# Decoder of two layers on one core: outer products from single rows in the feed-forward, maxima rows by two transfers a batch in the cross-attention

## The chip, the core and the metric

One NeuronCore of a Trainium2 chip runs the whole program once per execution. The metric is the device time of one execution in microseconds; the median of several runs counts. The engines are TensorE (PE), VectorE (DVE), ScalarE (ACT), GpSimd (POOL) and SyncE (SP), which here issues all transfers. PE writes its products to PSUM, which has eight banks of 512 fp32 words on each of 128 partitions.

## The reference, cut to what matters

Eight sequences of 256 tokens with 128 features pass through six sublayers, each followed by a residual add and a layer norm: a Mamba block, an mLSTM, a feed-forward, a retention block, a cross-attention and a mixture of experts. Two of them are touched. In the feed-forward (input `x` of 8 x 256 x 128, hidden width 512) each batch has weights of its own:

```python
lt = x[:, 1:17, :]
even, odd = lt[:, ::2, :], lt[:, 1::2, :]
m1 = (even[:, :4, :, None] * odd[:, :4, None, :]).reshape(B, H, D)
m2 = (even[:, 4:, :, None] * odd[:, 4:, None, :]).reshape(B, D, H)
h = einsum('bsd,hd->bsh', x, W1) + scale * einsum('bsd,bhd->bsh', x, m1) + b1
h = gelu(h)
out = einsum('bsh,oh->bso', h, W2) + scale * einsum('bsh,boh->bso', h, m2) + b2
```

So W1 and W2 of a batch get four outer products each, of pairs of token rows of that batch, times `scale`. The cross-attention has 16 heads of 8 features, 256 queries and 256 keys a batch: `softmax(q k / sqrt(8)) v`, with projections before and behind.

## The kernel before, in words

Every sublayer is a class with one method per engine; each engine runs the methods of the six classes one after the other, and semaphores order the engines. A batch's 256 tokens are two tiles of 128. `x_done[n]` counts the batches that sublayer n has finished.

**SP.** `program` (line 2488 on) issues, ahead of each sublayer's own transfers, the weights of the next sublayer into the memory of the sublayer before it, and waits for that one to finish all eight batches (`x_done[n - 2]`, line 2494). So ahead of the feed-forward's transfers stand the retention's weights, which wait for all batches of the mLSTM; ahead of the first rows of maxima stand the experts' weights.

**Feed-forward (`Ffn`, line 1086).** `sp` (line 1111) fetches the 16 token rows of all batches with four transfers to four partitions. `pool` scales the odd rows and spreads each even row out to a block row of 512 columns with zeros (`rows`, lines 1131 to 1137), two batches ahead, and adds the bias to the residual (line 1143). `pe` first turns all eight batches (`Turned`, line 574; ACT copies them to `xT`, line 588), then goes through the batches: `hidden(b)` (line 1176, 4 matmuls of 256 columns), `outer(b + 1)` (lines 1168 and 1169, two matmuls of 4 rows by 512 columns), `result(b - 1)` (line 1186, 8 matmuls of 128 columns). An fp32 matmul runs as two passes and shows as two instructions. PSUM banks 0 to 3 serve even batches and 4 to 7 odd ones: outer products, outer products, hidden halves; the result goes into the first hidden bank, so `hidden(b + 1)` waits for DVE's add of the result of batch b - 1. `dve` adds the outer products to W1 and W2 (lines 1218 and 1222), adds the result to the residual (line 1227), measures and applies the layer norm (lines 131, 136, 156). `act` applies the Gelu (line 1209). The middle batches are a hardware loop of two batches a turn.

**Cross-attention (`CrossAttention`, line 1735).** A batch is eight steps, each with a pair of heads. At step N PE computes the scores for the exponent (`exp_pair`, line 2040), the scores for the maxima 14 steps ahead (`max_pair`, line 2018), and the product with the values of two steps before (line 2057). DVE reduces each pair's scores to maxima (line 2202), ACT takes the exponents (line 2142). The scores share three pairs of banks in rotation, in an order that `uses_of_banks` (line 1723) lists. When the eight steps of maxima of batch b + 1 are done, POOL splits them into three bf16 parts (`split_max`, lines 1953 to 1956), PE turns them into rows at step `A_TURN` = 4 of batch b (line 2026), ACT copies the 48 rows (line 2133), and SP sends them into three extra rows of the query stack `QS` for each half of the heads (`maxima_in`, line 1890): 2 halves x 3 parts = six transfers of eight rows. The first `exp_pair` of a batch waits for them (`m_in`). Behind the rows of batch b + 1 SP fetches the stacks of batch b + 4 (line 1867). At step 3 DVE divides the mixed values of the batch before (lines 2209 and 2211), which PE turns at step 3 (`turn_mixed`, line 2067); at step 7 it adds the projected result and measures the layer norm.

Of the kernel before, what the change touches and what calls it, by code (L numbers as in the profile page):

```python
# [21 lines left out]
B = 8  # L22
# [1060 lines left out]
F_BLOCKS = F_HID // P  # L1083


class Ffn(Sublayer):
    def __init__(self, env, w, index):
# [3 lines left out]
        self.rows = sb("f_rows", [F_PAIRS, 4, B, P])  # L1091
        self.odd = sb("f_odd", [F_PAIRS, PAIR, 2, P])
        self.e1 = sb("f_e1", [F_PAIRS, PAIR, F_PAIRS, P])
        self.e2 = sb("f_e2", [F_PAIRS, PAIR, F_BLOCKS, P])
# [7 lines left out]
        self.rows_set = sem("f_rows_set")  # L1102
# [8 lines left out]
    def sp(self, sp):  # L1111
        env = self.env
        sp.wait_ge(env.x_done[self.index - 1], B)
        for kind, first in enumerate((1, 2, 9, 10)):
            sp.dma_start(self.rows[:, kind, :, :], env.X[first:first + 7:2, 0::NT, :]).then_inc(self.rows_in, 16)

    def pool(self, pool):
        env, w = self.env, self.w
        pool.memset(self.xb[:, :, :, :], 0.0).then_inc(self.y_done, PAIR)
        pool.memset(self.odd[:, :, :, :], 0.0).then_inc(self.delta_up, PAIR)  # L1120
        pool.memset(self.e1[:, :, :, :], 0.0).then_inc(self.w_sum, 2 * PAIR)
        pool.wait_ge(self.rows_in, 64)
        pool.wait_ge(self.delta_up, PAIR)
        pool.wait_ge(self.w_sum, 2 * PAIR)
        blk = w("blk")[0:F_PAIRS]

        def rows(b, p):
            row = lambda kind: self.rows[:, kind:kind + 1, bass.ds(b, 1), :].rearrange("p k a c -> p (k a c)")
            pool.wait_ge(self.delta_up, b + 1)
            for n in range(2):  # L1130
                pool.tensor_tensor(self.odd[:, p, n, :], row(2 * n + 1),
                                   w("scale")[0:F_PAIRS].broadcast_to([F_PAIRS, P]), ALU.mult)
            pool.tensor_tensor(self.e1[:, p, :, :], row(0).unsqueeze(1).broadcast_to([F_PAIRS, F_PAIRS, P]),
                               blk.unsqueeze(2).broadcast_to([F_PAIRS, F_PAIRS, P]), ALU.mult)
            ev = row(2).rearrange("p (q r) -> p r q", r=F_BLOCKS)
            shape = [F_PAIRS, F_BLOCKS, F_PAIRS, P // F_PAIRS]
            pool.tensor_tensor(
                self.e2[:, p, :, :].rearrange("p r (i q) -> p r i q", i=F_PAIRS), ev.unsqueeze(2).broadcast_to(shape),
                blk.unsqueeze(1).unsqueeze(3).broadcast_to(shape), ALU.mult).then_inc(self.rows_set, 1)

        def bias(b, p):
            pool.wait_ge(self.y_done, b + 1)
            pool.tensor_tensor(self.xb[:, p, :, :], env.X[:, bass.ds(b * NT, NT), :],
                               w("b2").unsqueeze(1).broadcast_to([P, NT, P]), ALU.add).then_inc(self.xb_done, 1)

        def element(b, p, first, last):
            if not (isinstance(b, int) and b >= B - PAIR):
                rows(b + PAIR, p)
            if not first:
                self.tail.root_pool(pool, b - 1, 1 - p)  # L1150
            if not last:
                bias(b + 1, 1 - p)

        rows(0, 0)
        rows(1, 1)
        bias(0, 0)
        elements(pool, element)
        self.tail.root_pool(pool, B - 1, 1)

    def pe(self, pe):  # L1160
        env, w, PS = self.env, self.w, self.env.ps
        self.turned.pe(pe)
# [27 lines left out]
        def element(b, p, first, last):  # L1190
            hidden(b, p)
            if not last:
                outer(b + 1, 1 - p)
# [1443 lines left out]
```

## Time and profile before

| what | us |
|---|---|
| median of 3 runs | 748.71 (748.63 to 752.01) |
| the profiled execution | 750.57 |
| its span | 748.8 |
| PE, DVE, ACT, POOL busy | 598.0, 406.7, 276.5, 219.6 |
| mean granted PE clock, as a share of 2.4 GHz | 0.843 |
| feed-forward, from the mLSTM's last batch to its own last | 248.75 to 322.74 |
| cross-attention, first exponent scores to its end | 483.34 to about 594 |

Times in the rows are microseconds from the start of the span. A row of the timeline merges neighbouring instructions of one line ("x8"); in brackets stands the idle time of the engine ahead of it and what ended that. PEld is the weight load of PE, SPq a transfer's issue on SP. In a row of a stretch each engine has its busy time, then the granted clock (1.00 is 2.4 GHz, 0.50 is 1.2 GHz), the share of the DMA engines and GB/s. The ends of matmuls are modelled: a duration has some 0.1 us of tail that the next instruction overlaps.

### The profile page before, as it was taken

The numbers are of one execution on the slowest core, as the hardware profiler recorded it, in microseconds if no ns is written. First come the engines' busy times: TensorE is split into PE (matmuls) and PEld (weight loads), VectorE is DVE, ScalarE is ACT, GpSimd is POOL, SyncE is SP. The second block draws the span as 40 slices with busy tenths as digits, with TensorE's granted clock in tenths as the row PEclk, the third lists the DMA queues.
The fourth block names the chain that finished last, engine by engine and source line by source line (L and its number), as shares of the span: only waits on it lengthen the run. The fifth ranks groups of instructions, "written<-read, shape, count | busy, mean of one in ns | idle before, by whom it ended". The sixth has DMA issues, their size and how long they took to land. (4 is left out here: it accounts for less than half of the span.)

```text
span 748.8 us, 14961 instructions
## 1 busy us (share of the span) xinstructions
PE 598.0 (80%) x5824; PEld 432.0 (58%) x5824; DVE 406.7 (54%) x1084; ACT 276.5 (37%) x598; POOL 219.6 (29%) x376
## 2 busy tenths in 40 slices
PE   5899997729985288958999495388998859999993
PEld 5687876415553156626887381133333548999992
DVE  2457667161877025553556466678883133556555
ACT  0332222231442223333444143166777413444441
POOL 1022332512353546462344251012234200011111
PEclk9999999575976579967999586599899757999997
DMA  9100000100000200001012505724300000000001
GB/s 323 44 1 1 0 1 1 33 0 22 3 3 2 71 0 0 1 22 44 3 46 84 88 1 147 231 45 72 62 4 3 1 1 0 1 1 1 0 1 56
DMA packets 25711, 26.57 MB, mean 35 GB/s; under 512 B 1584, under 2 KB 23344, under 8 KB 25008
## 3 DMA queue, kind: packets, MB, share of 16 engines
q1 hardware_dynamic: 25648, 25.69, 12.7%
q8 instruction: 44, 0.72, 0.4%
q14 instruction: 19, 0.16, 0.1%
HBM read 17.89 MB, written 7.54 MB: 34 GB/s over the span
## 5 line engine op out<-in xcount | busy, mean ns | idle before, releaser
L2202 DVE TENSOR_REDUCE arena<-ps 128x4 f32<-128x1024 f32 x64 | 76.7, 1220 | 19.5 <-PE ps L2018 18.9
L2357 ACT ACTIVATE arena<-ps,arena 128x256 f32<-128x256 f32 x128 | 53.7, 470 | 66.1 <-PE ps L2315 66.1
L2142 ACT ACTIVATE arena<-ps 128x1024 f32<-128x1024 f32 x64 | 64.7, 1023 | 33.2 <-PE ps L2040 32.2
L2325 PEld LDWEIGHTS ps<-arena 128*128 128x128 f32 x512 | 67.1, 192 | 3.3
L148 POOL TENSOR_TENSOR arena<-arena,w 128x2 f32<-128x2 f32 x48 | 9.4, 196 | 202.5 <-DVE arena L136 202.3
L2315 PE MATMUL ps<-xT,arena 128*128 128x256 f32 (+1 forms) x256 | 68.2, 392 | 0.0
L2325 PE MATMUL ps<-arena 128*128 128x128 f32 x512 | 67.2, 275 | 0.0
L2427 DVE SCALAR_TENSOR_TENSOR arena<-ps,arena 128x128 f32<-128x128 f32 (+1 forms) x128 | 39.1, 345 | 46.4 <-PE ps L2325 44.8
L317 PE MATMUL ps<-xT,arena 128*128 128x256 f32 (+3 forms) x256 | 61.0, 399 | 1.1 <-ACT arena L412 1.1
L317 PEld LDWEIGHTS ps<-xT,arena 128*128 128x128 f32 x256 | 50.9, 202 | 8.5 <-ACT arena L412 1.5
L2315 PEld LDWEIGHTS ps<-xT,arena 128*128 128x128 f32 x256 | 45.6, 198 | 4.3 <-issue 0.2
L156 POOL TENSOR_SCALAR X<-arena 128x128 f32<-128x128 f32 x48 | 37.7, 794 | 28.8 <-ACT arena L143 27.2
L2057 PE MATMUL ps<-arena 128*32 128x256 f32 x512 | 42.7, 408 | 0.3 <-ACT arena L2142 0.3
L2040 PE MATMUL ps<-arena 51*128 51x256 bf16 x256 | 26.9, 291 | 15.9 <-DMA arena<-arena 15.3
L2018 PE MATMUL ps<-arena 48*128 48x256 bf16 x256 | 29.5, 319 | 10.6 <-DVE arena L2202 6.7
L150 POOL TENSOR_TENSOR arena<-arena,w 128x2 f32<-128x2 f32 x48 | 33.5, 697 | 3.9 <-POOL arena L148 0.2
L412 ACT ACTIVATE arena<-ps,arena 128x256 f32<-128x256 f32 x32 | 15.0, 473 | 41.8 <-PE ps L317 41.8
L2040 PEld LDWEIGHTS ps<-arena 51*128 51x128 bf16 x256 | 7.6, 96 | 39.4 <-DMA arena<-arena 17.2
L581 PE MATMUL ps<-w,X 128*128 128x128 f32 x80 | 19.0, 374 | 13.8 <-ACT xT L588 8.6
L131 DVE BATCH_NORM_STATS2 arena<-arena 128x6 f32<-128x128 f32 (+1 forms) x112 | 27.1, 284 | 4.4 <-POOL arena L728 2.2
L1209 ACT ACTIVATE arena<-ps,arena 128x256 f32<-128x256 f32 x32 | 12.5, 474 | 45.7 <-PE ps L1176 45.7
L1218 DVE TENSOR_TENSOR arena<-arena,ps 128x512 f32<-128x512 f32 x8 | 5.5, 687 | 40.2 <-PE ps L1169 40.2
(305 smaller groups left out, 1198.0 us busy)
## 6 DMA issues: line engine op xcount, KB each, us to landing
arena<-a_stacks SPq DMA_DIRECT2D x32, 192.0 KB, 4.6
a_stacks<-arena SPq DMA_DIRECT2D x8, 384.0 KB, 2.8
arena<-in_w SPq DMA_DIRECT2D x1, 2260.0 KB, 10.3
a_stacks<-arena SPq DMA_DIRECT2D x8, 256.0 KB, 2.9
arena<-in_w SPq DMA_DIRECT2D x1, 1221.0 KB, 7.2
xT<-in_xT SPq DMA_DIRECT2D x1, 1024.0 KB, 6.8
arena<-in_taps SPq DMA_DIRECT2D x1, 1024.0 KB, 8.8
ctxT<-in_ctxT SPq DMA_DIRECT2D x1, 1024.0 KB, 13.4
```

Source lines behind the costliest of these rows:

```text
L150: pool.tensor_tensor(self.rstd[:, p, :], self.lnv[:, p, :], self.env.w0("minus_half"), ALU.pow).then_inc(self.rooted, 1)
L156: ins = dve.tensor_scalar(out(k), y[:, k, :], self.mv[:, p, k, 0:1], self.rstd[:, p, k:k + 1], ALU.subtract, ALU.mult)
L317: ins = pe.matmul(out[:, late:], self.taps[:, tap, j * P:(j + 1) * P], env.xT[:, b * T:(b + 1) * T - late], start=(late == 0), stop=(tap = ...
L2018: ins = pe.matmul(PS[:, k + i, c * T:(c + 1) * T], self.QS[self.place(i), slot, r, c * P:(c + 1) * P], self.KS[self.place(i), slot, r, :], ...
L2040: ins = pe.matmul(PS[:, k + i, c * T:(c + 1) * T], self.KS[rows(i), slot, r, c * P:(c + 1) * P], self.QS[rows(i), slot, r, :], start=True, ...
L2057: ins = pe.matmul(PS[A_COLS * m:A_COLS * (m + 1), misc(b), f * T:(f + 1) * T], self.V[:, b % PAIR, c, A_QUAD * f + m, A_COLS * j:A_COLS * ...
L2142: act.activation(self.E[:, Q % 2, 2 * (r % 2):2 * (r % 2) + 2, :, :], PS[:, k:k + 2, :].rearrange("p i (c t) -> p i c t", c=NT), ACT.Exp, ...
L2202: dve.tensor_reduce(mx[:, :, :, r], PS[:, k:k + 2, :].rearrange("p i (c k) -> p i c k", c=NT), AX.X, ALU.max).then_inc(self.mx_done, 1)
L2315: ins = pe.matmul(PS[:, e % 2, j * T:(j + 1) * T], w("W1")[:, c:c + P], x, start=True, stop=True)
L2325: ins = pe.matmul(PS[:, 2 + e % E_BANKS, k * P:(k + 1) * P], self.h[:, e % 4, j, k * P:(k + 1) * P], w("W2")[:, c:c + P], start=(j == 0), ...
L2357: ins = act.activation(self.h[:, n % 4, j, :], PS[:, n % 2, j * T:(j + 1) * T], ACT.Relu, bias=w("b1")[:, c:c + 1])
L2427: ins = dve.scalar_tensor_tensor(out=acc[:, k, :], in0=PS[:, 2 + e % E_BANKS, k * P:(k + 1) * P], scalar=gate[:, k, e:e + 1], in1=acc[:, k ...
```

## The change

In the feed-forward:
- The token rows go to partitions 0, 32, 64 and 96, by four transfers for each group of two batches, each group as soon as its two batches are finished and the group before has landed. POOL's spreading, its scaling and the zeroed buffers are gone.
- Each outer product is a matmul of one row by 128 columns, four side by side on rows 0, 32, 64 and 96 of the array, each into a bank of its own (0 to 3; W1's in the first 128 columns, W2's in the next). These banks serve every batch, so the outer products of a batch wait for both weight sums of the batch before. The hidden layer and the turned batch use banks 4 to 7.
- DVE multiplies by the scale in the same instruction that adds the weights (scalar_tensor_tensor). W2's sum writes and reads W2 in steps of 128 words.
- A batch is turned between the others (`turn(b + 1)` behind `hidden(b)`), not all ahead; the Gelu's table is loaded ahead; the loops are written out.

In the cross-attention:
- The parts of the maxima lie so that the 24 rows of a half follow one another; SP sends each half with one transfer of 24 rows to three partitions.
- `A_TURN` is 3: PE turns and ACT copies the maxima of the next batch at step 3.

```diff
 class Ffn(Sublayer):
+    OUTER_BANK, H_BANK = 0, 4
...
     def sp(self, sp):
         env = self.env
-        sp.wait_ge(env.x_done[self.index - 1], B)
-        for kind, first in enumerate((1, 2, 9, 10)):
-            sp.dma_start(self.rows[:, kind, :, :], env.X[first:first + 7:2, 0::NT, :]).then_inc(self.rows_in, 16)
+        for g in range(B // F_GROUP):
+            b = F_GROUP * g
+            sp.wait_ge(env.x_done[self.index - 1], b + F_GROUP)
+            for kind, first in enumerate((1, 2, 9, 10)):
+                sp.dma_start(self.rows[0:P:P // F_PAIRS, kind, b:b + F_GROUP, :],
+                             env.X[first:first + 7:2, NT * b:NT * (b + F_GROUP):NT, :]).then_inc(self.rows_in, 16)
+            sp.wait_ge(self.rows_in, 64 * (g + 1))
...
+        def turn(b):
+            pe.wait_ge(env.x_done[self.index - 1], b + 1)
+            if b >= PAIR:
+                pe.wait_ge(self.h_act, b - 1)
+            for k in range(NT):
+                ins = pe.transpose(PS[:, self.H_BANK + 2 * (b % PAIR) + 1, k * P:(k + 1) * P], env.X[:, b * NT + k, :], env.ident)
+            ins.then_inc(self.turned.up, 1)
+
+        def outer(b):
+            pe.wait_ge(self.rows_in, 64 * (b // F_GROUP + 1))
+            if b:
+                pe.wait_ge(self.w_sum, 2 * b)
+            for m in range(2):
+                for i in range(F_PAIRS):
+                    row = slice(32 * i, 32 * i + 1)
+                    ins = pe.matmul(PS[:, self.OUTER_BANK + i, m * P:(m + 1) * P], self.rows[row, 2 * m + 1, b, :],
+                                    self.rows[row, 2 * m, b, :], start=True, stop=True)
+            ins.then_inc(self.delta_up, 1)
...
+        turn(0)
+        outer(0)
+        for b in range(B):
+            hidden(b)
+            if b + 1 < B:
+                turn(b + 1)
+                outer(b + 1)
+            if b:
+                result(b - 1)
+        result(B - 1)
...
+        def add_w2(b):
+            blocks = lambda a: a.rearrange("p (r i q) -> p i q r", r=F_BLOCKS, i=F_PAIRS)
+            dve.scalar_tensor_tensor(out=blocks(self.W2[:, b % PAIR, :]),
+                                     in0=outer(1).rearrange("p i (q r) -> p i q r", r=F_BLOCKS), scalar=scale,
+                                     in1=blocks(w("W2")), op0=ALU.mult, op1=ALU.add).then_inc(self.w_sum, 1)
...
+        add_w1(0)
+        add_w2(0)
+        for b in range(B):
+            if b + 1 < B:
+                add_w1(b + 1)
+            if b >= 2:
+                norm(b - 2)
+            if b:
+                add(b - 1)
+            if b + 1 < B:
+                add_w2(b + 1)
...
-A_TURN = 4
+A_TURN = 3
...
             for i in range(2):
-                for s in range(A_SPLIT):
-                    row = 64 * i + A_ROWS + s
-                    first = s * A_HEADS + i * A_STACKS
-                    sp.dma_start(self.QS[row:row + 1, b % A_SLOTS, :, :],
-                                 self.mrow[first:first + A_STACKS, b % PAIR, :]).then_inc(self.m_in, 16)
+                row, n = 64 * i + A_ROWS, A_SPLIT * A_STACKS
+                sp.dma_start(self.QS[row:row + A_SPLIT, b % A_SLOTS, :, :],
+                             self.mrow[n * i:n * (i + 1), b % PAIR, :]).then_inc(self.m_in, 16)
```

## Rows read from the trace of the kernel before

**Rows 1.** Busy time by engine in two batches of the cross-attention (stretch, length, engines, clock).
```profile
523.38:538.35 14.97, 14.16 (x142) 5.49 (x142) 10.82 (x11) 9.29 (x11) 3.88 (x10) 0.78 0.23 33
538.35:550.90 12.55, 11.64 (x140) 4.62 (x140) 11.41 (x15) 9.23 (x11) 4.52 (x11) 1.00 0.37 66
```
**Rows 2.** Timeline of DVE in the cross-attention's batch 4: start, length, line.
```profile
542.89 1.23 DVE L2202 TENSOR_REDUCE arena<-ps 128x4 f32<-128x1024 f32 x1 [0.17 <-PE ps L2018]
544.04 0.36 DVE L2209 RECIPROCAL arena<-ps 128x32 f32<-128x32 f32 x1
...
546.48 1.23 DVE L2202 TENSOR_REDUCE arena<-ps 128x4 f32<-128x1024 f32 x1 [0.49 <-PE ps L2018]
547.96 2.52 DVE L2202 TENSOR_REDUCE arena<-ps 128x4 f32<-128x1024 f32 x2 [0.26 <-PE ps L2018]
```
**Rows 3.** Timeline of PE: first exponent scores of batches 0, 1, 3, 5, 7.
```profile
483.34 0.61 PE L2040 MATMUL ps<-arena 51*128 51x256 bf16 x4 [7.30 <-DMA arena<-arena]
...
496.48 0.39 PE L2040 MATMUL ps<-arena 51*128 51x256 bf16 x4 [1.74 <-DMA arena<-arena]
...
523.38 0.61 PE L2040 MATMUL ps<-arena 51*128 51x256 bf16 x4 [2.25 <-DMA arena<-arena]
...
550.91 0.39 PE L2040 MATMUL ps<-arena 51*128 51x256 bf16 x4 [0.48 <-DMA arena<-arena]
...
575.19 0.39 PE L2040 MATMUL ps<-arena 51*128 51x256 bf16 x4 [2.08 <-DMA arena<-arena]
```
**Rows 4.** Timeline of SP: the experts' weights, and a regular batch's rows of maxima.
```profile
471.53 0.69 SPq L2495 DMA_DIRECT2D arena<-in_w  x1
...
545.68 4.05 SPq L1896 DMA_DIRECT2D arena<-arena  x6
```
**Rows 5.** Timeline at the start of the feed-forward.
```profile
248.78 0.36 SPq L2495 DMA_DIRECT2D arena<-in_w  x1
...
256.68 0.74 POOL L1131 TENSOR_TENSOR arena<-arena 4x128 f32<-4x128 f32 x2 [6.12 <-DMA arena<-X]
...
259.75 2.04 PE L1168 MATMUL ps<-arena 4*128 4x512 f32 x2 [8.66 <-issue]
```
**Rows 6.** Timeline of the feed-forward's batches 3, 4 and 7.
```profile
285.41 1.99 PE L1176 MATMUL ps<-xT,arena 128*128 x8 [0.70 <-DVE arena L1227]
...
287.33 1.12 PE L1168 MATMUL ps<-arena 4*128 4x512 f32 x2
...
289.24 2.05 PE L1186 MATMUL ps<-arena 128*128 128x128 f32 x16
...
292.00 1.99 PE L1176 MATMUL ps<-xT,arena 128*128 x8 [0.71 <-DVE arena L1227]
...
292.64 0.65 DVE L1222 TENSOR_TENSOR arena<-arena,ps 128x512 f32<-128x512 f32 x1
...
311.37 1.99 PE L1176 MATMUL ps<-xT,arena 128*128 128x256 f32 x8 [0.51 <-DVE arena L1227]
```
**Rows 7.** Busy time by engine in two stretches of the feed-forward.
```profile
270.50:274.20 3.70, 3.61 (x9) 2.47 (x9) 0.54 (x1) 0.00 (x0) 2.28 (x3) 0.54 0.00 0
...
285.40:292.00 6.60, 5.88 (x29) 3.97 (x29) 3.61 (x10) 2.85 (x5) 4.55 (x7) 1.00 0.00 0
```
**Rows 8.** Timeline of PE in the mLSTM: 32-row passes and what follows them.
```profile
227.66 0.67 PE L788 MATMUL ps<-arena,ctxT 32*64 32x128 f32 x16
228.25 0.95 PE L849 MATMUL ps<-arena,ctok 128*128 128x408 f32 x2
```
**Rows 9.** Groups by line: out<-in, shapes, count, then busy us and mean ns.
```profile
L2187 DVE SCALAR_TENSOR_TENSOR xT<-ps,arena 128x512 f32<-128x512 f32 x4 | 3.0, 749 | 1.5 <-ACT arena L2122 1.5
...
L1137 POOL TENSOR_TENSOR arena<-arena 4x512 f32<-4x512 f32 x8 | 10.2, 1272 | 0.0
...
L1133 POOL TENSOR_TENSOR arena<-arena 4x512 f32<-4x512 f32 x8 | 8.3, 1032 | 0.0
```
**Rows 10.** Transfers: size and us from issue to landing.
```profile
arena<-in_w SPq DMA_DIRECT2D x1, 2260.0 KB, 10.3
```

## What the change does to the time: a prediction

> **What bounds the kernel now.** I read the busy times by stretch first, then the PE, DVE and SP rows of the two stages that the diff touches, and last single instructions that resemble the new ones. The two stages are independent of each other in time (the feed-forward runs from about 249 to 323 us, the cross-attention batches from 483 to 594), so their gains add.
>
> Cross-attention: in a regular batch DVE is busy 11.41 of 12.55 us [rows 1]. That is the floor. The rest is a few short waits of DVE for PE, 0.17, 0.49 and 0.26 us, together 0.92 [rows 2], which return in every regular batch. PE begins each batch with the exponent scores, and these wait for the rows of maxima: 7.30 us in the first batch, 1.74 in the second, 2.25 in the fourth, 2.08 in the last, and 0.48 in the regular ones [rows 3]. In the fourth batch the wait is followed by the lower clock: its 14.97 us have a mean granted clock of 0.78 against 1.00 [rows 1], 2.42 us more than a regular batch. What ends these waits is SP, which needs 4.05 us to issue six transfers, 0.68 each [rows 4]; the turn of the maxima that feeds it comes four steps ahead of the batch's end.
>
> Feed-forward: nothing runs on PE until 259.75, because the rows of the outer products are fetched by SP after the next stage's weights (issued at 248.78), land at 256.68, and are then spread out by POOL for 3 us [rows 5]. From the third batch on PE is the bound: 285.41, 292.00 and 311.37 are the starts of the hidden layer of batches 3, 4 and 7, so a batch costs 6.49 us in the mean [rows 6]. The first of these, 6.59 us, is made of hidden 1.92, outer products 1.91, result 2.05 (16 passes of 128 columns, 0.128 each) and 0.71 for the add on DVE that must free the bank. In it DVE is busy 3.61 of 6.60 us, ACT 2.85, POOL 4.55 [rows 7].
>
> **Feed-forward, step by step.**
> *Start.* Nothing in the diff lets SP fetch earlier: the new per-group waits for finished batches lie behind the weights' transfer, and that waits for all eight batches. The first group still lands behind those weights. POOL's spreading (256.68 to 259.75, 3.07 us) is gone; PE takes the rows itself. With a quarter of the bytes ahead of it the first group may land somewhat sooner; I take 0.3 off for that, 256.4 (an estimate; nothing rests on it). Outer products of one batch are now 8 matmuls, 16 passes, of 128 columns in four groups of 32 rows, each group with a bank of its own. The nearest rows are the 32-row passes of 128 columns of line 788: 16 passes take 0.59 us from their start to the next instruction's at the full clock [rows 8]. The lower clock doubles it to 1.2, as the old pair's rows do (2.04 in the first batch, 1.12 later [rows 5, 6]). So outer(0) ends at 257.6. `add_w1(0)` is a scalar_tensor_tensor over 512 columns of PSUM: 0.75 [rows 9] and 0.1 of hand-over, 258.4. hidden(0) at the lower clock is twice 1.9, 262.2. turn(1), now between the batches, is 4 passes of 128 columns, 0.5, here twice that; outer(1) 1.2, 264.4; `add_w1(1)` 265.3. hidden(1) costs 2 or 4 us by the clock; before, that batch saw a stretch at 0.54 [rows 7], so I take 3: 268.3. turn(2) and outer(2) 1.1, result(0) 2.05, add 0.7: hidden(2) begins at 272.2.
>
> *Cycle.* outer products 1.91 become 0.59, and a turn of 0.5, which used to stand ahead of the stage under the wait for the rows, now stands in every batch: 6.49 - 1.91 + 0.59 + 0.5 = 5.67. So hidden(3) begins at 277.9 instead of 285.41, a gain of 7.5, and the four batches from there to hidden(7) gain 0.82 each: 3.3. Were the clock low to the end of result(0), hidden(1), turn(2), outer(2) and result(0) would take 4.1 more; were it full from 262 on, 2.1 less. The end behind hidden(7) keeps its order and its length. The outer banks are no longer doubled, so outer(b+2) newly waits for `add_w2(b+1)`, and result(b) is queued behind it on PE. DVE goes from the end of a result (289.24 + 2.05) through add and moments to `add_w2`, whose old form ends at 293.29 [rows 6]: 2.0 us, 2.1 with the new form. PE comes to that wait after 0.7 + 1.9 + 0.5 = 3.1. It is free by 1.0 us. ACT's copy of a turned batch lies in its idle time, as 2.85 of 6.60 leave room. POOL loses four operations a batch. SP now waits for each group before the next; a group takes four issues of 0.68 and 1.8 of landing (549.1 to 550.91 in the rows of the maxima, [rows 3, 4]), 4.5 us, and serves two batches of 5.7. Its later work, the next weights, waits for the whole stage anyway.
>
> Sum of the stage: 7.5 + 3.3 = 10.8, bounds 6.7 and 12.9.
>
> **Cross-attention, step by step.**
> Two issues in place of six save 4 x 0.68 = 2.7 us from turned rows to the last issue, and the turn at step 3 instead of 4 comes about one step, 1.6 us, sooner; the chain has 4.3 us more room. The trace shows no transfer of 24 runs into three partitions. By its 8-run neighbours it costs nothing more to issue, and a landing of 1 us more would still fit; so every wait but the first is gone: 1.74 in batch 1, 2.08 in batch 7, and in batch 3 1.77 beyond the regular 0.48 with the 2.42 us of the lower clock behind it.
> The Trainium skill says in "DMA: Bandwidth & Descriptors", section "Why a DMA increments its semaphore by 16 and not by 1", that a copy runs on the largest number of engines up to 16 that divides the slowest dimension of both sides: three here (24 and 3) where the old ones had eight. No row of before shows such a copy; by that rule the first batch's rows would trail the weights no less than now, its 1.1 below would fall to 0, and the sum would be 21.8 instead of 22.9.
> *First batch.* Its rows queue behind the experts' weights, issued at 471.53 and landing 10.3 us later at 481.83 [rows 4, 10]. PE starts at 483.34. The shorter issue cannot pull it ahead of these weights; I take 482.2, a gain of 1.1 (0 if the rows trail as long as now, 2.7 if the queue does not hold them).
> *Regular batches.* DVE runs through PE's wait of 0.48 (it has the add and the moments then), so that wait alone is worth nothing; what counts is DVE's own 0.92. The 0.49 is the turn's doing: the turn takes a place in the rotation of three bank pairs, so the next maximum's scores wait until DVE has finished the one before. At step 3 the division of the batch before stands right there on DVE, two instructions of which the first takes 0.36 [rows 2], and covers it. In exchange the division waits for PE's `turn_mixed`, which is now behind the turn: I take 0.3 for that, an estimate. So 0.6 of 0.92 is gained, in five batches 3.0; bounds 0 and 0.92 each. POOL's split of the maxima, which the turn waits for, starts when DVE has done the step-1 maximum, two steps ahead; I count nothing for it.
> Sum: 1.1 + 1.74 + 2.08 + 1.77 + 2.42 + 3.0 = 12.1; bounds 8.0 and 15.3.
>
> **The whole.** 10.8 + 12.1 = 22.9. The profiled execution took 750.57 us (its span 748.8 and 1.8 around it): 727.7. It lies 1.86 above the median of 748.71, and no row says where; I take a quarter of that off, 727.2, and leave the rest in the lower end.
>
> **Rivals.**
> *The outer products do not run side by side* (16 passes of 128 columns in turn, 2.05 as in the result, twice that at the lower clock). Then every cycle costs 1.46 more, seven times 10.2, and the first two at the lower clock as much again, 2.9; 10.8 - 13.1 leaves the stage 2.3 longer: 750.57 - 12.1 + 2.3 = 740.8. For it: no row has a single-row operand. Against: line 788's 16 passes in 0.59. Chance 0.10.
> *The cross-attention keeps its regular cycle*: the DVE bubbles come back elsewhere, and the slow transfer of batch 3 (its cause is not in the rows) hits another place with its clock drop. It gains 12.1 - 3.0 - 4.2 = 4.9: 735.0. For it: DVE at 11.41 of 12.55 leaves little. Chance 0.16.
> *Slower: `add_w2` becomes the bound.* It reads and writes W2 in steps of 512 bytes, in runs of 4 in the PSUM operand. From 1.8 us on (0.75 and the 1.0 free) it holds outer(b+2), and with it result and hidden; each us beyond costs seven times, and with 22.9 won elsewhere the sign turns at 5.1 us, seven times the row of 0.75. At 7 us the kernel takes 727.7 + 7 x 5.2 = 764. For it: POOL's product with a step of 16 bytes costs 1.27 against 1.03 without [rows 9]. Against: that is a quarter, not a factor; by it `add_w2` is 0.93 and hidden. Chance 0.04. The Trainium skill, "SBUF — State Buffer", section "Door 1: The DMA port swizzle", says that SBUF has lines of 16 bytes and that each access to a new line pays a penalty, without a price; every element of `add_w2` is such an access; no row of before shows it on DVE.
> *The change does not take effect on the path* (the feed-forward's PE stays at the lower clock, some 11 us a batch with all passes doubled, for as many batches as it takes to spend the 22.9 us, four): about the old time, 748. Chance 0.04.
>
> **Chances.** Forecast 0.66, 722 to 736 on its own bounds (gains of 28.2 to 14.7 off 750.57). The range takes in the second rival and the median's offset: 720.5 to 738; the serial outer products stay out. About 0.5% (3.7 us) is what a measurement can tell from none. Faster 0.66 + 0.16 + 0.10 = 0.92, same 0.04, slower 0.04.
>
> **What would show it.** The first outer product on PE at about 256.4 and hidden(2) near 272; hidden starts 5.7 apart with 16 outer passes in some 0.6; `add_w2` under 1.8 us and no wait of PE for it. In the cross-attention two issues of 0.7 per batch, PE's wait for maxima gone in all batches but the first, the first near 482.2, regular batches at 12.0 with DVE the bound, and no low clock in batch 3. Wrong would make it: serial outer passes, an `add_w2` of several us, or a 24-run transfer that takes over 5 us to land.

## The result and the profile after

The changed kernel takes 719.91 us (median of 4 runs, 715.43 to 721.50) against 750.36 (4 runs, 748.63 to 753.39): ratio 0.958, 95% interval 0.952 to 0.964. The forecast was 727.2 (720.5 to 738): right in its sign and in the two stages that carry the gain, too small, and 0.6 us outside the range. The profiled execution took 719.95, its span is 718.2: 30.6 us less than the span before. Between marks that both traces have, they went here:

| stretch | before | after | gain | forecast |
|---|---|---|---|---|
| issue of the retention's weights to its first moments (feed-forward) | 75.25 | 58.61 | 16.6 | 10.8 |
| from there to the issue of the experts' weights (retention) | 147.50 | 144.56 | 2.9 | 0 |
| from there to the first exponent scores | 11.81 | 9.97 | 1.8 | 1.1 |
| these to the experts' first sort (cross-attention) | 119.24 | 110.48 | 8.8 | 11.0 |
| the rest | 395.0 | 394.6 | 0.4 | 0 |

Feed-forward after, timeline of PE (start, length, line; in brackets the idle time and what ended it), to be held against [rows 5, 6]:

```profile
254.63 1.24 PE L1155 MATMUL ps<-arena 1*128 1x128 f32 x16 [14.76 <-DMA arena<-X]
256.94 3.60 PE L1166 MATMUL ps<-xT,arena 128*128 128x256 f32 x8 [1.07 <-DVE arena L1223]
...
262.38 1.97 PE L1166 MATMUL ps<-xT,arena 128*128 128x256 f32 x8 [0.96 <-DVE arena L1223]
...
267.76 1.97 PE L1166 MATMUL ps<-xT,arena 128*128 128x256 f32 x8 [0.56 <-issue]
...
273.14 1.97 PE L1166 MATMUL ps<-xT,arena 128*128 128x256 f32 x8 [0.56 <-issue]
274.94 0.38 PE L1145 MATMUL ps<-w,X 128*128 128x128 f32 x2
275.25 0.73 PE L1155 MATMUL ps<-arena 1*128 1x128 f32 x16
275.91 2.05 PE L1177 MATMUL ps<-arena 128*128 128x128 f32 x16
278.52 1.96 PE L1166 MATMUL ps<-xT,arena 128*128 128x256 f32 x8 [0.56 <-issue]
```

The starts of the lines 273.14 to 278.52 give the cycle: hidden 1.80, turn 0.31, outer products 0.66, result 2.05, add 0.56, in all 5.38 where 6.49 stood. DVE in the same batch, its wait for PE and the strided weight sum:

```profile
272.62 0.42 DVE L1236 TENSOR_TENSOR arena<-arena,ps 128x256 f32<-128x256 f32 x1 [0.69 <-PE ps L1177]
...
273.83 1.08 DVE L1228 SCALAR_TENSOR_TENSOR arena<-ps,arena 128x512 f32<-128x512 f32 x1
```

It ends at 274.91; the outer products that wait for it start at 275.25.

Cross-attention after, PE: starts of batches 0, 1, 4, 5, 6 and 7 (compare [rows 3]), and the last turn of maxima:

```profile
461.83 0.61 PE L2046 MATMUL ps<-arena 51*128 51x256 bf16 x4 [6.00 <-DMA arena<-arena]
...
473.30 0.39 PE L2046 MATMUL ps<-arena 51*128 51x256 bf16 x4
...
509.94 0.39 PE L2046 MATMUL ps<-arena 51*128 51x256 bf16 x4
...
522.18 0.39 PE L2046 MATMUL ps<-arena 51*128 51x256 bf16 x4
...
534.43 0.39 PE L2046 MATMUL ps<-arena 51*128 51x256 bf16 x4
...
539.50 0.27 PE L2032 MATMUL ps<-identb,arena 128*48 128x128 bf16 x2 [1.22 <-POOL arena L1962]
...
545.44 0.39 PE L2046 MATMUL ps<-arena 51*128 51x256 bf16 x4
```

No batch but the first waits for the rows of maxima. A regular batch takes 12.25 (509.94 to 522.18), not 12.0. Batch 6 has a new wait: the turn, now at step 3, stands 1.22 us for POOL's split. DVE in a regular batch:

```profile
516.46 0.36 DVE L2215 RECIPROCAL arena<-ps 128x32 f32<-128x32 f32 x1 [0.63 <-PE ps L2073]
...
519.79 2.52 DVE L2208 TENSOR_REDUCE arena<-ps 128x4 f32<-128x1024 f32 x2 [0.25 <-PE ps L2024]
```

The 0.17 and 0.49 of [rows 2] are gone; 0.63 for `turn_mixed` is new.

### The profile page after: what moved, and what is told of

It reads as the page before. It is cut to its first block and busy times, and to the rows that moved or that the text cites. A ratio compares the mean times of both kernels' runs of the same rounds, so it can differ in the third digit from the quotient of the medians.

```text
span 718.2 us, 14997 instructions
## 1 busy us (share of the span) xinstructions
PE 575.0 (80%) x5920; PEld 425.1 (59%) x5920; DVE 406.7 (57%) x1084; ACT 272.7 (38%) x595; POOL 194.2 (27%) x341
## 5 line engine op out<-in xcount | busy, mean ns | idle before, releaser
L2208 DVE TENSOR_REDUCE arena<-ps 128x4 f32<-128x1024 f32 x64 | 75.0, 1216 | 9.6 <-PE ps L2024 9.1
L2363 ACT ACTIVATE arena<-ps,arena 128x256 f32<-128x256 f32 x128 | 53.6, 470 | 66.1 <-PE ps L2321 66.1
L412 ACT ACTIVATE arena<-ps,arena 128x256 f32<-128x256 f32 x32 | 15.0, 473 | 41.8 <-PE ps L317 41.7
L1634 DVE TENSOR_TENSOR arena<-ps,arena 128x1024 f32<-128x1024 f32 x16 | 19.5, 1217 | 10.2 <-PE ps L1463 10.2
L2024 PEld LDWEIGHTS ps<-arena 48*128 48x128 bf16 x256 | 10.1, 101 | 24.7 <-DVE arena L2208 9.9
L517 DVE SCALAR_TENSOR_TENSOR arena<-arena,ps 128x256 f32<-128x256 f32 x16 | 7.0, 477 | 30.4 <-PE ps L360 30.4
```

Source lines behind the costliest of these rows:

```text
L2024: ins = pe.matmul(PS[:, k + i, c * T:(c + 1) * T], self.QS[self.place(i), slot, r, c * P:(c + 1) * P], self.KS[self.place(i), slot, r, :], ...
L2208: dve.tensor_reduce(mx[:, :, :, r], PS[:, k:k + 2, :].rearrange("p i (c k) -> p i c k", c=NT), AX.X, ALU.max).then_inc(self.mx_done, 1)
L2363: ins = act.activation(self.h[:, n % 4, j, :], PS[:, n % 2, j * T:(j + 1) * T], ACT.Relu, bias=w("b1")[:, c:c + 1])
```

## The experiments

In kernels that change one thing, stages are compared by the marks of the table above: a single execution differs from the next by several us, mostly with the time that PE spends at the lower clock. The mLSTM, which no edit but that of SP's order touches, takes 98.3 us from the issue of one weights to the next in four of the profiled executions, with 32 to 36 us of it at the lower clock, and 105.2 to 105.4 in nine others, with 56 to 64. So the totals of single executions (those without a ratio) decide nothing here.

**Each edit alone.** The kernel before with the new `Ffn` only, and with the new cross-attention only.

> The kernel before with the feed-forward's edit alone. The profiles show the feed-forward 16.7 us shorter after the change (last batch of the mLSTM to its own end, 74.0 to 57.3) and the untouched retention 2.9 shorter (from its first moments to the issue of the experts' weights, 147.5 to 144.6). Theory A: the retention's 2.9 follow from the feed-forward's earlier end, by the clock that PE is granted at the retention's end. Then this kernel shows both, 750.4 - 16.7 - 2.9 = 730.8 us, and its cross-attention keeps the old batch starts (waits of 1.7, 2.2 and 2.1 us, regular batches 12.55). Theory B: the 2.9 belong to the cross-attention's edit or to the single execution; then the retention takes 147.5 and the kernel 733.7.

> The kernel before with the cross-attention's edit alone. After the change the first batch starts 1.8 us sooner behind the experts' weights and the first seven batches take 83.6 instead of 91.9, so 10.1 us. Theory A (the retention's gain belongs to the feed-forward's shift): retention 147.5 as before, the kernel 750.4 - 10.1 - 0.8 behind the stage = 739.5 us. Theory B: the retention takes 144.6 here too, the kernel 736.6. By both, regular batches of 12.25.

Measured: 726.09 us, ratio 0.974 (0.969 to 0.978), and 742.75, ratio 0.994 (0.990 to 0.997). The feed-forward brings 22 us of the 30, the cross-attention 6; theory A's times, 730.8 and 739.5, are missed by 4.7 and 3.3. The retention took 144.3 with the first and 147.5 with the second, as theory A has it; the next kernel speaks against its reason. Not expected: with the feed-forward's edit alone, PE's waits at the batch starts are

```profile
476.24 0.39 PE L2048 MATMUL ps<-arena 51*128 51x256 bf16 x4 [1.18 <-DMA arena<-arena]
...
501.37 0.39 PE L2048 MATMUL ps<-arena 51*128 51x256 bf16 x4 [0.48 <-DMA arena<-arena]
513.93 0.39 PE L2048 MATMUL ps<-arena 51*128 51x256 bf16 x4 [0.48 <-DMA arena<-arena]
...
550.78 0.39 PE L2048 MATMUL ps<-arena 51*128 51x256 bf16 x4 [2.08 <-DMA arena<-arena]
```

Batch 3 (501.37) has neither the 2.25 us nor the low clock, though nothing of the cross-attention was changed.

**The kernel before once more**, unchanged.

> The kernel before, unchanged, profiled once more. It separates what belongs to the kernel from what belongs to one execution. Theory A: the slow rows of batch 3 (wait of 2.25 us and 2.4 us of lower clock behind it) and the drop of the clock in the feed-forward's second hidden layer were chance of the one execution: here batch 3 takes 12.56 us, and the feed-forward differs from 74.0 by some us. Theory B: they belong to the kernel, and return: batch 2 of 14.3 us, batch 3 of 15.0, feed-forward 74.0. By both the waits of 1 to 2 us of batches 1 and 7 and regular batches of 12.55 return.

Measured: 744.27 us in this execution. Batch 3 is slow again, as theory B has it (its 74.0 for the feed-forward did not return, 79.2):

```profile
520.02 0.61 PE L2040 MATMUL ps<-arena 51*128 51x256 bf16 x4 [2.35 <-DMA arena<-arena]
534.66 0.39 PE L2040 MATMUL ps<-arena 51*128 51x256 bf16 x4 [0.48 <-DMA arena<-arena]
```

The retention, though, took 144.23: its 2.9 us are a matter of the execution and no part of the change. So is much of the feed-forward's start. From the issue of the retention's weights to that of the next ones the old feed-forward took 73.98, 79.21, 76.84 and 77.78 in four executions (the last with the added waits of the next kernel), the new one 57.38, 62.40, 58.11, 57.33 and 57.72 in five: 76.95 and 58.59 in the mean. The profiled execution from which I forecast was the fastest of the four.

**Instruction load moved.** The view of the DMA queues, for 520 to 524 us of the kernel before and for 498 to 502 of the kernel with the new feed-forward alone (queue, packets, MB, share), around the landing of batch 3's rows:

```profile
q1 hardware_dynamic: 922, 0.45, 61.7%
q8 instruction: 1, 0.02, 1.4%
q14 instruction: 1, 0.01, 1.3%
```

```profile
q1 hardware_dynamic: 315, 0.14, 12.6%
q8 instruction: 1, 0.02, 1.4%
```

In the kernel before two loads run here, the first from 521.1, 0.7 us behind the issue of the last row; in the other the one load runs at 498.7, ahead of that issue. The second window lies 1.8 us earlier against the last issue, so the rows of q1, mostly the stacks of a later batch, are not to be compared; the four us from 499.8, which match, hold 1026 packets of q1 and no load. So I put waits that are already fulfilled into PE's program, where PE is idle:

```diff
         pe.wait_ge(self.turned.ready, self.turned.all)
+        for _ in range(96):
+            pe.wait_ge(env.x_done[self.index - 1], B)
```

> The kernel before with 96 waits that are already fulfilled added to PE's program ahead of the feed-forward's outer products, where PE stands idle for 8.7 us; nothing else. In both profiles of the kernel before two transfers of instructions run at the moment at which the rows of batch 3 land late (wait 2.25 and 2.35 us); in the other kernels they run elsewhere, and no batch has such a wait. Theory A: PE's instruction load delays the rows; 96 more instructions shift it by about 4 us, and batch 3 waits 0.5 us as its neighbours do, batches 2 and 3 take 12.6 instead of 14.4 and 14.7, the kernel gains 4 us or shows the slow wait in another batch. Theory B: the load of another engine's instructions, or something else that is fixed in the program, delays them: batch 3 is as slow as before (wait over 2 us).

Measured: 746.57 us; the starts of batches 1, 2 and 3:

```profile
491.76 0.41 PE L2042 MATMUL ps<-arena 51*128 51x256 bf16 x4 [3.03 <-DMA arena<-arena]
507.24 0.39 PE L2042 MATMUL ps<-arena 51*128 51x256 bf16 x4 [2.06 <-DMA arena<-arena]
520.92 0.39 PE L2042 MATMUL ps<-arena 51*128 51x256 bf16 x4 [0.48 <-DMA arena<-arena]
```

Theory A: batch 3 is free, and the slow rows now stand in batches 1 and 2. Instruction loads begin at 489.3 and 505.0, 0.4 and 0.5 us behind the issue of the last row; ahead of batch 3 one begins at 518.2, before that issue. That moving the program's instructions moves the late rows is shown, by one execution with the added waits against two without.

The single packets of the trace narrow the step. Each of the six transfers moves eight packets of 512 bytes, and each of these is followed by one update of the semaphore. In batch 3 of the kernel before seven of the last eight updates came at 521.42 to 521.54, the eighth at 523.33. The load is one packet of 16 KB, from 521.08 to 521.98, and a single update packet follows it at 522.02. Batch 3 of the second execution and batches 1 and 2 with the added waits show the same: seven in time, the eighth 1.6 to 1.9 us behind them, and a single update packet 0.04 to 0.05 us behind the end of the load. After the change a transfer of 24 rows meets a shorter load (505.13 to 505.44): 16 of its packets run before 505.1, the last eight from 505.44 on. So part of a transfer stands until the load is through; that both lie on one DMA engine fits, but the records name none. Why the semaphore counts only 1.2 to 1.35 us behind that packet, where 0.3 is usual, is open. Not every such load holds a row: with the feed-forward's edit alone one began at 488.2, 0.6 behind the last issue, and batch 2's rows were in time.

**The two parts of the cross-attention's edit.** Two long transfers with the turn at step 4 (`A_TURN = 4`), and six short ones with the turn at step 3:

```diff
-                sp.dma_start(self.QS[row:row + A_SPLIT, b % A_SLOTS, :, :],
-                             self.mrow[n * i:n * (i + 1), b % PAIR, :]).then_inc(self.m_in, 16)
+                for s in range(A_SPLIT):
+                    row = 64 * i + A_ROWS + s
+                    first = (A_SPLIT * i + s) * A_STACKS
+                    sp.dma_start(self.QS[row:row + 1, b % A_SLOTS, :, :],
+                                 self.mrow[first:first + A_STACKS, b % PAIR, :]).then_inc(self.m_in, 16)
```

> The changed kernel with the turn of the maxima at step 4 again, so with the two long transfers alone. Theory A: the shorter issue (1.5 instead of 4.05 us) alone takes away the waits of batches 1 and 7; the earlier turn brings only the 0.3 us of a regular batch (12.25 against 12.55), and costs in batch 6, where it waits 1.22 us for POOL's split. Then regular batches are 12.55, no wait for the rows in batch 7, batch 6 takes 9.7 instead of 11.0, and the kernel is within 0.5 us of the changed one. Theory B: without the earlier turn the rows come late again: a wait of 0.5 to 1 us in batches 1 and 7, the kernel 2.5 to 4 us slower than the changed one.

> The changed kernel with the maxima sent by six transfers of eight rows again, the turn left at step 3: the earlier turn alone. Theory A: a step is 1.5 us, so the rows land 1.5 us sooner than before the change; the wait of 0.48 in the regular batches goes (12.25), batch 1 keeps at most 0.3, and batch 7 keeps 1.5 to 2, since its turn waits for POOL's split (1.22 us) and the 4.05 us of issue follow; 1.5 to 2.5 us slower than the changed kernel. Theory B: a landing of the long transfers is so much slower than that of the short ones that nothing is lost by six: no wait in any batch but the first, same time as the changed kernel.

Measured: 715.78 and 721.63 us. Two transfers at step 4: no batch but the first waits, as theory A says, but a regular batch takes 12.12, not 12.55; batch 6 takes 9.74. DVE there:

```profile
512.21 0.35 DVE L2215 RECIPROCAL arena<-ps 128x32 f32<-128x32 f32 x1
...
514.64 1.23 DVE L2208 TENSOR_REDUCE arena<-ps 128x4 f32<-128x1024 f32 x1 [0.49 <-PE ps L2024]
516.12 2.52 DVE L2208 TENSOR_REDUCE arena<-ps 128x4 f32<-128x1024 f32 x2 [0.26 <-PE ps L2024]
```

The turn's 0.49 is there, and still the batch is 0.43 shorter than before: what is gone is PE's wait of 0.48 at the batch's start. Six transfers at step 3: 12.25, batch 6 11.01, and no wait in any batch but the first, as theory B has it, so my 1.5 to 2 us for batch 7 were wrong. Theory B's reason, a slow landing of the long transfers, is not borne out: with six, 11.04 us lie between the experts' weights and the first scores; with two, 9.85 to 10.66, in eleven kernels of the study. Each part alone takes away all the later waits. On top of the two transfers the earlier turn costs 0.13 in a regular batch and 1.27 in batch 6, and gives some of it back at the two ends: the cross-attention takes 109.8 us with step 4 and 110.5 with step 3.

**The order at step 3.**

```diff
+            if b and r == 3:
+                turn_mixed(b - 1)
             if r == A_TURN and b + 1 < B:
                 turn_max(b + 1)
             if N >= 2:
                 value_half(N - 2)
             if b:
-                if r == 3:
-                    turn_mixed(b - 1)
```

> The changed kernel with one line moved: at step 3 PE turns the mixed values of the batch before (turn_mixed) ahead of the turn of the maxima and of the product with the values, no longer behind both. After the change DVE waits 0.63 us in each regular batch for turn_mixed. Theory A: that wait is the price of the order on PE; it falls under 0.2, a regular batch takes 11.8 instead of 12.25, the kernel gains 2 to 2.5 us (717.5). Theory B: turn_mixed waits for ACT's copy, and PE's queue waits with it, so the scores of the next maxima come late and the wait goes there: 12.25, no gain.

Measured: 715.58 us, ratio 0.956 (0.951 to 0.962) to the kernel before. A regular batch takes 11.67:

```profile
503.37 0.39 PE L2046 MATMUL ps<-arena 51*128 51x256 bf16 x4
...
515.04 0.39 PE L2046 MATMUL ps<-arena 51*128 51x256 bf16 x4
```

DVE in this batch:

```profile
509.18 0.34 DVE L2215 RECIPROCAL arena<-ps 128x32 f32<-128x32 f32 x1
```

Theory A: DVE no longer waits for `turn_mixed`, and the cross-attention is 107.2 instead of 110.5. The ratio alone, 0.956 beside 0.958, does not tell the two kernels apart.

**Are the outer products side by side?**

```diff
-                    row = slice(32 * i, 32 * i + 1)
+                    row = slice(0, 1)
```

> The changed kernel, but all four outer products of a pair take their operands from partition 0, so that they stand on the same rows of the array (the weight sums are then wrong, as three of the four pairs are left out; the instructions are as many and as large). Theory A: the 16 passes in 0.66 us rest on the four groups of rows running side by side; on one group they take 2.0 us as the result's 16 passes do, a cycle becomes 6.7 instead of 5.38, and the kernel takes 730. Theory B: single-row passes are short in any case; 0.7 us, cycle 5.4, kernel 720.

Measured: 728.73 us. Timeline of PE, outer products and result of one batch:

```profile
274.82 2.05 PE L1155 MATMUL ps<-arena 1*128 1x128 f32 x16
276.80 2.05 PE L1177 MATMUL ps<-arena 128*128 128x128 f32 x16
```

1.98 us instead of 0.66, a cycle of 6.70: theory A. This kernel leaves out three of the four pairs, with as many instructions. The gain of the cycle rests on the four groups of rows.

**How late may the strided sum be?** DVE's W2 sum is carried out twice:

```diff
             dve.scalar_tensor_tensor(out=blocks(self.W2[:, b % PAIR, :]),
...
-                                     in1=blocks(w("W2")), op0=ALU.mult, op1=ALU.add).then_inc(self.w_sum, 1)
+                                     in1=blocks(w("W2")), op0=ALU.mult, op1=ALU.add).then_inc(self.w_twice, 1)
+            dve.wait_ge(self.w_twice, b + 1)
+            dve.scalar_tensor_tensor(out=blocks(self.W2[:, b % PAIR, :]),
...
+                                     in1=blocks(w("W2")), op0=ALU.mult, op1=ALU.add).then_inc(self.w_sum, 1)
```

> The changed kernel with DVE's sum for W2 carried out twice (the second waits for the first and writes the same values). It asks how much slower this strided operation (1.08 us) could be before it holds PE. Theory A (by the trace after: it ends at 274.91 and PE reaches the outer products that wait for it at 275.25, 0.34 later): the second one makes PE wait, a cycle becomes 6.1 to 6.3 us instead of 5.38, and the kernel takes 5 us more. Theory B (by the prediction, free by 1.0 us): 1.2 us more costs 0.2 a cycle, the kernel 1 to 1.5 us more.

Measured: 721.90 us. PE now waits for it, the cycle is 6.32, and the feed-forward 4.9 us longer than after the change (the whole only 2.0, since the other stages were shorter in this execution):

```profile
275.40 0.73 PE L1156 MATMUL ps<-arena 1*128 1x128 f32 x16 [0.86 <-DVE arena L1233]
```

Theory A. Of the second sum's 1.12 us 0.94 came through, so 0.2 us were free, not 1.0.

**Why the rows land sooner.** All eight batches in one set (`F_GROUP = 8`); then the rows to partitions 0 to 3 (`self.rows[0:F_PAIRS, ...]`), in groups of two and of eight.

> The changed kernel, but the token rows of all eight batches come by one set of four transfers, as before the change (64 KB instead of 16 KB ahead of the first outer product). Theory A: the rows' many small packets run on few DMA engines and stand there between packets of the weights, so the weights' landing and the rows' depend on their number: weights land in 7.2 us instead of 5.2, first outer product 2.0 us later (about 256.7), the kernel 722. Theory B: the earlier landing comes from the new destination partitions (0, 32, 64, 96 instead of 0 to 3); then the weights still land in 5.2 and the first outer product starts within 0.4 us of 254.6, the kernel within 0.5 of the changed one.

> The changed kernel with the token rows sent to the neighbouring partitions 0 to 3, as before the change, instead of 0, 32, 64 and 96, still in groups of two batches; all outer products take their operands from partition 0, as in the kernel with serial outer products (three of the four pairs are left out). Read from the issue of the retention's weights to the first outer product, which was 5.9 us in five executions with groups of two. Theory A: the neighbouring partitions make the rows trail: 6.3 us or more. Theory B: the count of packets alone: 5.9.

> The same with the rows of all eight batches at once, so with the transfers of the kernel before. Theory A (destination): the first outer product starts 7.9 us behind the issue of the weights, as POOL's first spreading did before (7.9 to 8.1 us); eight batches at once on partitions 0, 32, 64 and 96 took 6.6. Theory B: 6.6 here too, and the 1.3 us more of the kernel before lie with POOL's own start behind the landing.

Measured from the issue of the weights to the first outer product: 6.55 (250.52 to 257.07) with eight batches; 6.39 (248.61 to 255.00) and 7.78 (246.81 to 254.59) with neighbouring partitions; 5.94 after the change. The last of them, by SP and PE:

```profile
246.81 0.36 SPq L2501 DMA_DIRECT2D arena<-in_w  x1
```

```profile
254.59 3.78 PE L1155 MATMUL ps<-arena 1*128 1x128 f32 x16 [16.61 <-DMA arena<-X]
```

That is the old 7.9 to 8.1 within 0.3. Together the two steps give 1.8 us: spreading the destination 1.2 with eight batches and 0.45 with two, fetching a quarter at a time 1.4 on neighbouring partitions and 0.6 on spread ones. Each of the three kernels ran once; groups of two on spread partitions gave 5.6 to 6.0 in seven executions, so the 0.45 is little more than their spread. With eight batches 6.55 lies at neither theory's number (7.9, and 6.3 at most); with neighbouring partitions both are theory A's. The weights land 5.2 to 5.7 behind their issue in all of these. The totals, 721.58, 736.85 and 738.58 us, say nothing on this: each is one execution, and the last two kernels also have the serial outer products. The Trainium skill, "SBUF — State Buffer", section "Door 1: The DMA port swizzle", says which port a partition lies on: by its rule 0 to 3 share one port, while 0 and 32 are on one and 64 and 96 on another. These runs agree in direction; they don't show the ports.

**Rows ahead of the weights.**

```diff
             for m, layer in enumerate(layers):
+                if isinstance(layer, Ffn):
+                    layer.sp(sp)
                 if m + 1 < len(layers):
                     n, buf = packed[m + 1]
...
-                layer.sp(sp)
+                if not isinstance(layer, Ffn):
+                    layer.sp(sp)
```

> The changed kernel with SP's fetch of the token rows moved ahead of the retention's weights, so that a group's rows are fetched when its two batches are finished, not behind a 1221 KB transfer that waits for all eight. Theory A: the feed-forward's start hangs on the queue behind these weights (first outer product 5.9 us behind their issue). Then the first outer product runs right behind the first turn (about 240), the hidden layer of batch 0 waits for ACT's copy of the turned batch only (248.8 instead of 256.9), and the kernel gains 8 us, 4 of which the lower clock can take back: 712 to 716. Theory B: the fetch in the middle of the mLSTM delays that stage, or the lower clock lasts until the same moment as now (260 to 267), so that what is gained ahead is lost behind: 719 to 721.

Measured: 710.95 us, ratio 0.949 (0.944 to 0.954) to the kernel before. The first outer product runs during the mLSTM's last batch, and PE then waits for ACT's copy:

```profile
234.28 1.24 PE L1155 MATMUL ps<-arena 1*128 1x128 f32 x16
243.23 3.78 PE L1166 MATMUL ps<-xT,arena 128*128 128x256 f32 x8 [7.71 <-ACT xT L1197]
```

Against ACT's table load, which ends the mLSTM, hidden(0) starts 8.2 us sooner than after the change (1.7 behind it instead of 9.9). Theory A; 5.7 of the 8.2 were left at the end of the stage in this execution, where the clock was low until 253.

**All together**: rows early, `turn_mixed` first, and the last turn of maxima at step 4.

> The changed kernel with three edits: the token rows fetched ahead of the retention's weights, the turn of the mixed values ahead of that of the maxima, and the last batch's maxima turned at step 4 instead of 3 (where POOL's split is ready). Theory A: the three are independent: the cross-attention from the first exponent scores to the experts' first sort takes 106.5 us (107.2 with the second edit alone, and 0.7 less in batch 6), the feed-forward starts as with the first edit alone, the kernel takes 706 to 707.5 us. Theory B: one of the gains was that of a clock drawn in another execution; then 709 to 711, no better than the first edit alone.

Measured: 709.62 us (706.03 to 713.48, 4 runs), ratio 0.950 (0.946 to 0.953). The cross-attention takes 106.5, as expected, and batch 6 9.74:

```profile
523.57 0.39 PE L2050 MATMUL ps<-arena 51*128 51x256 bf16 x4
533.31 0.39 PE L2050 MATMUL ps<-arena 51*128 51x256 bf16 x4
```

By the stages the three edits add up (theory A). By the medians the whole is not told apart from the rows alone (theory B), since executions of one kernel lie 7 us apart. Both lie 9 to 10 us under the changed kernel by their medians and 6 to 7 by the ratios to the kernel before (0.949 and 0.950 beside 0.958); the intervals overlap at their ends.

## Why the prediction was right and wrong

*The sum.* 30.6 us were gained between the two profiled executions, 22.9 were forecast. The feed-forward gave 5.8 more (1.5 at its start, 3.0 in its first two batches, 1.4 in its cycles), the cross-attention with its start 1.5 less, the retention 2.9 and the rest 0.4 that the sum did not have.

*Feed-forward, start.* The first outer product came at 254.63, not 256.4. The failed step is "I take 0.3 off for that, 256.4 (an estimate; nothing rests on it)". Everything rested on it: PE is idle there, so each microsecond of landing goes straight into the sum, and it had no bounds; 2.05 were measured where 0.3 stood. The change of destination partitions, worth 1.2 with all batches at once and 0.45 beside the smaller groups, was not looked at.

*Feed-forward, clock.* From hidden(0) to hidden(2) I counted 13.8 us, with the clock low in most of it; 10.82 were measured, with the clock up from 260.3. With the feed-forward's edit alone it rose at about 267, and 15.9 were needed. Stretches from the first outer product to that rise, after the change and with the edit alone (length, engines, granted clock third from the end):

```profile
254.63:260.37 5.74, 4.67 (x24) 3.69 (x25) 1.75 (x2) 0.00 (x0) 0.00 (x0) 0.51 0.02 5
```

```profile
249.26:267.51 18.25, 15.64 (x85) 12.31 (x85) 4.79 (x7) 3.69 (x10) 0.00 (x0) 0.52 0.01 3
```

The short stretch is the usual one: the clock rose 5 to 7 us behind the first outer product in six executions of the new feed-forward and 18 in one, while in the old one it rose for good 14 to 26 us behind it in four. So the earlier rise goes with the change, which the forecast did not have; why is open. The term was rightly named as the uncertain one, but its bounds (2.1 less, 4.1 more) were joined to one old execution as if that were fixed; that one lay 3 us under the mean of four. Judged mean against mean the stage gained 18.4, and my upper bound was 12.9.

*Feed-forward, cycle.* 5.38 against 5.67. The outer products were right (0.66 against 0.59, from line 788 [rows 8]). The turn costs 0.31, not 0.5: I counted four passes at the price of the result's, and its row shows two instructions. Hidden layer and add came out 0.12 and 0.15 shorter than in the cycle of 6.59, of which the mean of 6.49 had taken in 0.10. Over five cycles that is 1.4 us.

*The W2 sum.* Hidden, as forecast (1.08 against 0.93 priced). But the margin of 1.0 us was wrong: DVE needs 2.33 from the end of a result, not 2.1 (there the sum stood at 0.75), and PE is back after 2.67, not 3.1. The slower rival would have begun at about 1.3 us, not 1.8.

*Cross-attention, waits of single batches.* The waits of batches 1 and 3 went, 1.7 and (with the clock behind it and what these two batches gain as regular ones) 4.4 us. Of batch 3 I wrote that its cause is not in the rows; it moves with the program's instructions, which the feed-forward's edit shifts as well. Either edit alone removes these 4 us (with the feed-forward's, batches 2 and 3 take 12.56 each, where 14.33 and 14.97 stood), so they must not be counted to both. Batch 7's wait brought 0.7, not 2.08: "I count nothing for POOL's split" is the step that failed. In the last batch that is turned there are no more maxima to reduce, PE runs ahead, and the turn meets POOL.

*Cross-attention, regular batches.* 0.30 each, not 0.6. Two errors stand against each other. PE's wait of 0.48 "is worth nothing" was wrong: it is worth 0.43, as the kernel with the turn at step 4 shows. In the rows of before it was seen as a DVE wait of 0.17 only, since the rest lies in the row that merges three reductions: 3.62 for three, where 4.58 for four run back to back after:

```profile
539.10 3.62 DVE L2202 TENSOR_REDUCE arena<-ps 128x4 f32<-128x1024 f32 x3
```

```profile
511.25 4.58 DVE L2208 TENSOR_REDUCE arena<-ps 128x4 f32<-128x1024 f32 x4
```

And the division's wait for `turn_mixed`, taken at 0.3, is 0.63.

*First batch.* It gained 1.8 us, not 1.1, and not the 0 of the other sum, 21.8: the transfers of 24 rows did not trail the weights as long as the six did (each moves its 24 packets with three updates, where a transfer of eight packets had eight).

*Elsewhere.* The retention's 2.9 us, which lie in the measured profile and not in the sum, come and go with the execution; they are luck.

*The rivals.* The serial outer products were priced at 1.46 a cycle; 1.32 was measured when they were forced. The regular cycle came out half-way between the forecast (0.6) and its rival (0), and no slow batch came back elsewhere. The range missed by 0.6 us. Bounds on the landing would have taken the time in; so would a retention as long as in the profile before.

## What to carry to other kernels

A term that an idle engine waits for needs bounds on both sides like any other, however small it looks, and the clock of a stage that begins cold should be forecast from several executions. When two edits are each long enough to hide the same wait, the second one brings only its cost; here the earlier turn was such a one. A late small transfer that appears in one batch alone can hang on where the program's instructions are loaded: add fulfilled waits to an idle engine and see whether it moves.

## What the runs showed of the hardware that was not expected

- Ninety-six fulfilled waits on PE, 230 us ahead, moved a landing delay of 2 us from batch 3 to batches 1 and 2 (one execution). In all four such batches seven of the last eight packets landed in time, and the eighth 1.6 to 1.9 us behind them, after a 16 KB packet of instructions.
- Transfers of token rows let PE start 0.45 us (two batches) and 1.2 us (eight) later on partitions 0 to 3 than on 0, 32, 64 and 96 (one execution each).
- Sixteen single-row fp32 passes of 128 columns take 0.66 us on four groups of rows and 1.98 on one, at the full clock.
- A scalar_tensor_tensor of 512 columns takes 0.75 us, and 1.08 when it reads one operand and writes its result in steps of 512 bytes.
- From the first work behind an idle stretch of about 15 us the granted clock stayed at the lower level for 5 to 7 us in six executions of the same feed-forward and for 18 in another.
